# A fused attention and mixture-of-experts kernel: one reordering on VectorE, one scaling moved, and matmuls without a reader taken out and put in

## The chip, the cores and the metric

The kernel runs on one core of a Trainium2 chip, in one launch. The metric is the device time of that core in microseconds (us), lower is better; three runs of the kernel before gave 444.23, 445.5 and 446.46, the median is 445.5.

## What is computed

A pre-norm transformer block on 32 sequences of 256 tokens with 128 channels, all float32. With `LN` a layer norm without weights:

```
x1  = x  + attention(LN(x))
out = x1 + experts(LN(x1))
```

The attention has 16 heads of 8 channels. Token 0 of each sequence attends to all 256 tokens (the global part). Of the other 255, two windows of 32 tokens (starting at tokens 1 and 129) attend within themselves (the local part); all other tokens get zero context, so for them the attention is the output bias. The experts are a gated network: gate logits over 8 experts, the best two are taken, softmax over their two logits weighs them, and each expert computes `(silu(h w0) * (h w1)) wo` with 256 hidden channels.

## The kernel before, in words

**Tiles and stages.** The 8192 tokens are 16 tiles of 512 (two sequences each). The first stage, up to about 200 us, works through the tiles in a software pipeline of 17 steps `s` = 0 to 16 (`NT` = 16). The second stage runs 140 blocks of 128 rows each, 70 for the lower-numbered expert of each token and 70 for the other; rows were sorted by expert in DRAM before (GpSimd scatters them by index, `scatter`, L365), and each block loads its expert's weights by a number from a table. In step `s` the pipeline does the projections and scores of tile `s`, the softmax and context of tile `s-1`, the output projection and x1 of tile `s-2`, and the gate of tile `s-3`.

**Order.** There is no planner: each engine has one queue, written out by hand as a loop over `s`, and the engines meet through semaphores. What stands first in an engine's queue and waits holds up all behind it.

- VectorE, step `s`: `window_scores(s-1)` (L702 on, a maximum per row of the local scores, L704, and the subtraction, L706), `normalise2(s-3)` (L693 on: four instructions L696 that write the normalised rows of x1, one for each 128 tokens), `global_context(s-2)` (L746, L749), `global_scores(s-1)` (L713 to L717), `classes` in steps where a batch of tiles ends (5, 7, 9, 11, 13, 15, 16), `turn_window_probs(s-1)` (L722), `turn_global_probs(s-1)` (L727, L730), `add_attention(s-2)` (L754), `statistics2(s-2)` (L656 to L689), `window_context(s-1)`, `places` in the steps that have `classes`, `top_two(s-3)` (L760, L763).
- TensorE, step `s`: `turn_x1(s)`, `project_out(s-2)`, `project_qk(s)`, `window_context(s-1)` (L1058), ranks, `score_experts(s-3)` with one filler per 128 tokens, `project_v(s)`, `turn_global_probs(s-1)` (L1049), `score_windows(s)` (L1031), `mix_global(s-1)` (L1071), `fold_keys(s)`, `turn_context`, `project_mix` (L1078), `score_global(s)` (L1040), `turn_x2(s-2)` (L1107, four transposes of the rows that `normalise2` wrote).
- ScalarE: among others the exponentials, `keep_pgT` (copies the turned global probabilities, L542), `keep_x2T` (L553), and in the second stage `split_x` (x_hi, L578).
- GpSimd, step `s`: `spread_q_first`, `scale1` (L348, L350), from step 8 to 15 `rest_weights` (L370, a 128x512 subtraction), `scatter` of four times 128 rows, `scale2(s-2)` (L355: the factor that `normalise2` needs).

**Fillers.** `keep_busy(bank, n)` (L994) issues `n` bf16 matmuls of 512 columns whose result nobody reads. They stand in steps 0 and 1 at five places, in `score_experts` (368 columns), and at the head of `turn_x2`: two in steps 2 to 15 (for all tiles but the last two), six in step 16. The last tile's `turn_x2` has none.

**Global probabilities.** The exponentials of the 64 global rows (two sequences of 32 rows, 16 of them heads) are in `pg`, unnormalised. VectorE takes the reciprocal of their sums and writes a 64x64 diagonal matrix of them, `grec_diag` (L730). TensorE multiplies `pg` with that matrix (L1049), which turns and scales in one matmul; in float32 a matmul runs as two passes, so two matmuls are four.

**Hand-over.** After step 16 TensorE starts `turn_x(0)`, the transpose of block 0, which waits for the block's load (SyncE, after the first table of VectorE, L865, and the scatters). `up(0)` follows behind `project_out(15)` and `score_experts(14)`.

Of the kernel before, what the change touches and what calls it, by code (L numbers as in the profile page):

```python
# [5 lines left out]
def preln_attention_moe_kernel(  # L6
# [21 lines left out]
    ALU = mybir.AluOpType  # L28
# [3 lines left out]
    NSEQ, SEQ, E = x.shape  # L32
# [4 lines left out]
    P = 128  # L37
# [3 lines left out]
    NT = NTOK // TOK  # L41
    NC = NTOK // P
    NS = TOK // SEQ
# [54 lines left out]
    with ctx:  # L98
        def sb(name, shape, dt=fp32):
            return ctx.enter_context(nc.sbuf_tensor(name, shape, dt))  # L100
# [44 lines left out]
        ctx_rec, ctx_rows = sb("ctx_rec", [P, HG, 4]), sb("ctx_rows", [P, E])  # L145
        U = sb("U", [P, NS * GR])
        gmax, gtop, gshift, gsum, grec = (sb(n, [NS * GR, 1]) for n in ("gmax", "gtop", "gshift", "gsum", "grec"))
        pg, grec_diag = sb("pg", [NS * GR, SEQ]), sb("grec_diag", [NS * GR, NS * GR])
        pgT = sb("pgT", [P, 2, NS * GR])
        gmix = sb("gmix", [P, NS * GR])  # L150
        zmask, zctx = sb("zmask", [P, NS, GR]), sb("zctx", [P, NS])
# [46 lines left out]
        def xt_bank(b):  # L198
# [11 lines left out]
         V_done, v_heads_ready, q_glob_ready, U_done, U_ready) = (  # L210
            sem(n) for n in ("stats1_ready", "scale1_ready", "xn1_ready", "T1_done", "xT_ready", "QK_done",
                             "q_first_ready", "qk_ready", "V_done", "v_heads_ready", "q_glob_ready", "U_done", "U_ready"))
        (S_done, G_done, ws_ready, gshift_ready, wp_ready, pg_ready, wpT_ready, diag_ready, PGT_done, pgT_ready,
         CT_done, rows_ready, TR_done, C_ready, mix_done, gmix_ready, Z_done, zctx_ready, O_done, x1_ready) = (
            sem(n) for n in ("S_done", "G_done", "ws_ready", "gshift_ready", "wp_ready", "pg_ready", "wpT_ready",
                             "diag_ready", "PGT_done", "pgT_ready", "CT_done", "rows_ready", "TR_done", "C_ready", "mix_done", "gmix_ready",
                             "Z_done", "zctx_ready", "O_done", "x1_ready"))
        stats2_ready, scale2_ready, xn2_ready, T2_done, x2T_ready, LG_done, top_ready = (
            sem(n) for n in ("stats2_ready", "scale2_ready", "xn2_ready", "T2_done", "x2T_ready", "LG_done", "top_ready"))
# [17 lines left out]
        def has(t):  # L237
            return 0 <= t < NT
# [412 lines left out]
        def _(dve):  # L651
# [72 lines left out]
            def turn_global_probs(t):  # L724
                dve.wait_ge(pg_ready, t + 1)
                need(dve, PGT_done, t)
                v.reciprocal(grec[:], gsum[:])  # L727
                dve.drain()
                n = NS * GR
                v.tensor_scalar(grec_diag[:], ident[0:n, 0:n], grec[:, 0:1], None, ALU.mult).then_inc(diag_ready, 1)  # L730

            def window_context(t):
                dve.wait_ge(CT_done, t + 1)
# [173 lines left out]
                    last.then_inc(wv_ready, 1)  # L907
            split_bias()
            for s in range(NT + 1):
                if has(s - 1):  # L910
                    window_scores(s - 1)
                if has(s - 3):
                    normalise2(s - 3)
                if s == 2:
                    dve.wait_ge(pool_consts, 1)
                if has(s - 2):
                    global_context(s - 2)
                if has(s - 1):
                    global_scores(s - 1)
                m = batch_ending(s - 4)  # L920
                if m is not None:
                    classes(m)
                if has(s - 1):
                    turn_window_probs(s - 1)
                    turn_global_probs(s - 1)
# [62 lines left out]
        def _(pe):  # L988
            mm = nc.tensor.matmul

            def keep_busy(bank, n, first=0):

                for i in range(n):
                    mm(F[:, bank, first:TOK], ones_b[:], filler[:, first:TOK], start=True, stop=True)  # L994
# [47 lines left out]
                last.then_inc(G_done, 1)  # L1042

            def turn_global_probs(t):
                pe.wait_ge(pg_ready, t + 1)
                pe.wait_ge(diag_ready, t + 1)
                n = NS * GR
                for c in range(SEQ // P):
                    last = mm(F[:, 3, SEQ + c * n:SEQ + (c + 1) * n], pg[:, c * P:(c + 1) * P], grec_diag[:], start=True, stop=True)  # L1049
                last.then_inc(PGT_done, 1)  # L1050

            def window_context(t):
# [39 lines left out]
            def turn_x2(t):  # L1092
# [10 lines left out]
                if t < NT - 1:  # L1103
                    keep_busy(6, 2 if t < NT - 2 else 6)
# [128 lines left out]
            for s in range(NT + 1):  # L1233
# [5 lines left out]
                if has(s - 2):  # L1239
                    project_out(s - 2)  # L1240
                keep_busy(7, idle)
                if has(s):
                    project_qk(s)
                if has(s - 1):
# [5 lines left out]
                    score_experts(s - 3, 1)  # L1250
                if has(s):
                    project_v(s)
                if has(s - 1):
                    turn_global_probs(s - 1)
                keep_busy(7, idle)
                if has(s):
                    score_windows(s)
                if has(s - 1):
# [71 lines left out]
```

## Time and profile before

| | |
|---|---|
| median of three runs | 445.5 us |
| the profiled execution | 444.95 us |
| its span, first to last instruction | 443.2 us |
| TensorE busy | 417.2 us (94%) |
| VectorE busy | 307.7 us (69%) |
| ScalarE busy | 255.7 us (58%) |
| GpSimd busy | 256.5 us (58%) |
| mean granted TensorE clock | 0.987 of full |

The busy share is an average over both stages. TensorE's matmuls overlap, so its busy time is an upper bound of what it needs. In the rows of the trace PE is TensorE's matmul, PEld its weight load, DVE VectorE, ACT ScalarE, POOL GpSimd, SP SyncE.

### The profile page before, as it was taken

To read this page: it belongs to the slowest core of one execution; us is meant where nothing else is said; L and a number is where in the kernel's file an instruction comes from. 1 tells how busy PE (TensorE), PEld (TensorE's weight loads), DVE (VectorE), ACT (ScalarE), POOL (GpSimd) and SP (SyncE) were. 2 spreads that over 40 slices of the span, in tenths; PEclk is the share of its full clock that TensorE was granted. 3 is DMA by queue.
4 is the path that set the end of the run, shared out by engine and by line. 5 is a ranking of instruction groups with operands and counts; after the bars stand their busy time and mean duration, and the time that the engine had idled before them with its cause. 6 is when DMAs were issued, how large, how long until landed. Compare 5 with 4: busy or idle time off the path is not lost.

```text
span 443.2 us, 13092 instructions
## 1 busy us (share of the span) xinstructions
PE 417.2 (94%) x3676; PEld 340.4 (77%) x3676; DVE 307.7 (69%) x1436; ACT 255.7 (58%) x820; POOL 256.5 (58%) x319
## 2 busy tenths in 40 slices
PE   7889999999999999897999899999999999999993
PEld 3568887877777778765877677888888888888882
DVE  5468989898989898866677767556555555555552
ACT  3867777777677767414544444555555555555551
POOL 5033215576777767553677765566666666666565
PEclk9999999999999999979999999999999999999997
DMA  5935001111111111136345776765544444444310
GB/s 158 248 101 211 2 1 51 50 50 51 50 50 40 51 46 53 63 92 201 110 133 154 237 231 189 201 205 179 166 125 122 139 128 132 127 127 138 107 43 17
DMA packets 43727, 50.74 MB, mean 114 GB/s; under 512 B 7030, under 2 KB 38010, under 8 KB 43658
## 3 DMA queue, kind: packets, MB, share of 16 engines
q1 hardware_dynamic: 34986, 28.66, 24.3%
q0 software_dynamic: 8672, 21.25, 13.5%
q8 instruction: 32, 0.52, 0.5%
q14 instruction: 37, 0.30, 0.2%
HBM read 26.25 MB, written 24.82 MB: 115 GB/s over the span
## 4 chain that ended last, share of the span: by engine, by line
PE 51%; DVE 18%; issue 12%; DVEq 6%; POOL 4%; ACT 3%; SPq 2%; DMA 2%; POOLq 1%; ACTq 0%
PE F L1223 11%; PE F L1200 7%; PE F L1202 6%; PE F L1201 6%; PE F L1213 5%; PE F L1172 3%; DVE XP L696 3%; POOL out_dram L376 3%; DVE stats L656 2%; PE F L994 2%; PE F L1031 2%; DVE wmax L704 2%; DVEq L748 2%; DVE top_no L763 1%; DVEq L714 1%
## 5 line engine op out<-in xcount | busy, mean ns | idle before, releaser
L573 ACT ACTIVATE sil<-F 128x256 f32<-128x256 f32 x140 | 53.8, 384 | 109.9 <-PE F L1202 109.9
L883 DVE TENSOR_TENSOR hid<-sil,F 128x256 f32<-128x256 f32 x140 | 58.8, 420 | 79.8 <-ACT sil L573 79.8
L376 POOL DMA_INDIRECT high_rows<-xg x70 | 68.3, 975 | 41.1 <-issue 23.7
L1223 PE MATMUL F<-W,hT 128*128 x560 | 89.6, 283 | 1.5 <-ACT hT L583 0.9
L376 POOL DMA_INDIRECT out_dram<-xg x70 | 67.9, 970 | 39.6 <-issue 28.3
L1223 PEld LDWEIGHTS F<-W,hT 128*128 128x128 f32 x560 | 73.3, 191 | 3.9 <-issue 2.3
L365 POOL DMA_INDIRECT low_rows<-XP,dst x64 | 64.5, 1008 | 19.7 <-issue 18.4
L1200 PE MATMUL F<-W,x_hi 128*128 x140 | 67.5, 482 | 0.1
L1202 PE MATMUL F<-W,x_lo 128*128 x140 | 55.3, 395 | 0.0
L583 ACT ACTIVATE hT<-F 128x256 f32<-128x256 f32 x140 | 54.6, 390 | 1.3 <-PE F L1213 1.3
L1201 PE MATMUL F<-W,x_hi 128*128 x140 | 55.1, 394 | 0.0
L1213 PE MATMUL F<-ident,hid 128*128 128x128 f32 x280 | 53.6, 273 | 0.0
L355 POOL TENSOR_TENSOR rstd<-var,half_power 128x4 f32<-128x4 f32 x16 | 16.5, 1031 | 61.5 <-DVE var L689 61.5
L894 DVE SCALAR_TENSOR_TENSOR xg<-F,xg 128x128 f32<-128x128 f32 x140 | 47.9, 342 | 3.8 <-PE F L1223 3.3
L1172 PE MATMUL F<-ident,xg 128*128 128x128 f32 x140 | 38.7, 277 | 5.3 <-DVE x_lo L887 2.7
L887 DVE TENSOR_TENSOR x_lo<-F,x_hi 128x128 fp32r<-128x128 f32 x140 | 39.7, 283 | 5.3 <-ACT x_hi L578 5.3
L1213 PEld LDWEIGHTS F<-ident,hid 128*128 128x128 f32 x280 | 34.4, 141 | 10.5
L994 PE MATMUL F<-filler,ones_b 128*128 128x512 bf16 (+1 forms) x131 | 40.7, 383 | 1.7 <-DVE ones_b L898 1.7
L578 ACT ACTIVATE x_hi<-F 128x128 fp32r<-128x128 f32 x140 | 38.1, 272 | 4.1 <-PE F L1172 4.0
L1172 PEld LDWEIGHTS F<-ident,xg 128*128 128x128 f32 x140 | 19.8, 142 | 17.5 <-issue 8.1
L656 DVE BATCH_NORM_STATS2 stats<-XP 128x6 f32<-128x128 f32 x128 | 27.7, 278 | 4.2 <-DMA XP<-_attn_hidden_states_dram 2.6
L1200 PEld LDWEIGHTS F<-W,x_hi 128*128 128x128 f32 x140 | 26.7, 191 | 5.2 <-issue 2.8
(197 smaller groups left out, 815.1 us busy)
## 6 DMA issues: line engine op xcount, KB each, us to landing
xg<-low_rows SPq DMA_DIRECT2D x70, 130.0 KB, 2.6
xg<-high_rows SPq DMA_DIRECT2D x70, 130.0 KB, 2.1
XP<-_attn_hidden_states_dram SPq DMA_DIRECT2D x16, 256.0 KB, 5.2
W_in<-in_L_ffn_w_kernel_dram SPq DMA_DIRECT2D x2, 1024.0 KB, 8.0
low_rows<-pad_rows SPq DMA_DIRECT2D x9, 130.0 KB, 1.9
high_rows<-pad_rows SPq DMA_DIRECT2D x9, 130.0 KB, 2.3
high_rows<-xg POOLq DMA_INDIRECT x70, 2.8
out_dram<-xg POOLq DMA_INDIRECT x70, 2.3
```

The costliest lines, as they stand in the source:

```text
L365: g.indirect_dma_start(rows[0], bass.IndirectOffsetOnAxis(ap=dst[:, c:c + 1], axis=0), XP[:, c], None, bounds_check=NROWS - 1, oob_is_err= ...
L376: g.indirect_dma_start(to, bass.IndirectOffsetOnAxis(ap=xg[:, q, col:col + 1].bitcast(u32), axis=0), src, None, bounds_check=last, oob_is_ ...
L573: s_.activation(sil[:, b % NUP], up_bank(b)[:, 0:H], ACT.Silu).then_inc(sil_ready, 1)
L583: s_.activation(hT[:, b % 2], ht_bank(b)[:, 0:H], ACT.Copy).then_inc(hT_ready, 1)
L883: v.tensor_tensor(hid[:, b % NUP], sil[:, b % NUP], up_bank(b)[:, H:2 * H], ALU.mult).then_inc(hid_ready, 1)
L994: mm(F[:, bank, first:TOK], ones_b[:], filler[:, first:TOK], start=True, stop=True)
L1172: nc.tensor.transpose(xt_bank(b)[:, 0:P], xg[:, q, XN:XN + E], ident[:]).then_inc(XT_done, 1)
L1200: mm(up_bank(b), x_hi[:, b % NUP], hi, start=True, stop=False)
L1201: mm(up_bank(b), x_hi[:, b % NUP], lo, start=False, stop=False)
L1202: mm(up_bank(b), x_lo[:, b % NUP], hi, start=False, stop=True).then_inc(UP_done, 1)
L1213: last = nc.tensor.transpose(ht_bank(b)[:, c * P:(c + 1) * P], hid[:, b % NUP, c * P:(c + 1) * P], ident[:])
L1223: last = mm(Y[:, 0:E], hT[:, b % 2, c * P:(c + 1) * P], w2_[:, bass.ds(expert * (HC * E) + c * E, E)], start=(c == 0), stop=(c == HC - 1))
```

## The change

Four things change. `normalise2(s-3)` stands ahead of `window_scores(s-1)` in VectorE's step. `grec_diag` is gone: VectorE multiplies `pg` itself, in place, by the reciprocals (64x256), and TensorE turns `pg` by two transposes. `turn_x2` has fillers only for tile 14 (six, in step 16). In step 16 there are nine fillers in bank 0: four in front of `window_context`, two in front of `turn_global_probs`, three behind it.

```
--- before.py
+++ after.py
@@ -145,7 +145,7 @@
         ctx_rec, ctx_rows = sb("ctx_rec", [P, HG, 4]), sb("ctx_rows", [P, E])
         U = sb("U", [P, NS * GR])
         gmax, gtop, gshift, gsum, grec = (sb(n, [NS * GR, 1]) for n in ("gmax", "gtop", "gshift", "gsum", "grec"))
-        pg, grec_diag = sb("pg", [NS * GR, SEQ]), sb("grec_diag", [NS * GR, NS * GR])
+        pg = sb("pg", [NS * GR, SEQ])
         pgT = sb("pgT", [P, 2, NS * GR])
         gmix = sb("gmix", [P, NS * GR])
         zmask, zctx = sb("zmask", [P, NS, GR]), sb("zctx", [P, NS])
@@ -210,10 +210,10 @@
          V_done, v_heads_ready, q_glob_ready, U_done, U_ready) = (
             sem(n) for n in ("stats1_ready", "scale1_ready", "xn1_ready", "T1_done", "xT_ready", "QK_done",
                              "q_first_ready", "qk_ready", "V_done", "v_heads_ready", "q_glob_ready", "U_done", "U_ready"))
-        (S_done, G_done, ws_ready, gshift_ready, wp_ready, pg_ready, wpT_ready, diag_ready, PGT_done, pgT_ready,
+        (S_done, G_done, ws_ready, gshift_ready, wp_ready, pg_ready, wpT_ready, pg_even, PGT_done, pgT_ready,
          CT_done, rows_ready, TR_done, C_ready, mix_done, gmix_ready, Z_done, zctx_ready, O_done, x1_ready) = (
             sem(n) for n in ("S_done", "G_done", "ws_ready", "gshift_ready", "wp_ready", "pg_ready", "wpT_ready",
-                             "diag_ready", "PGT_done", "pgT_ready", "CT_done", "rows_ready", "TR_done", "C_ready", "mix_done", "gmix_ready",
+                             "pg_even", "PGT_done", "pgT_ready", "CT_done", "rows_ready", "TR_done", "C_ready", "mix_done", "gmix_ready",
                              "Z_done", "zctx_ready", "O_done", "x1_ready"))
         stats2_ready, scale2_ready, xn2_ready, T2_done, x2T_ready, LG_done, top_ready = (
             sem(n) for n in ("stats2_ready", "scale2_ready", "xn2_ready", "T2_done", "x2T_ready", "LG_done", "top_ready"))
@@ -726,8 +726,7 @@
                 need(dve, PGT_done, t)
                 v.reciprocal(grec[:], gsum[:])
                 dve.drain()
-                n = NS * GR
-                v.tensor_scalar(grec_diag[:], ident[0:n, 0:n], grec[:, 0:1], None, ALU.mult).then_inc(diag_ready, 1)
+                v.tensor_scalar(pg[:], pg[:], grec[:, 0:1], None, ALU.mult).then_inc(pg_even, 1)
 
             def window_context(t):
                 dve.wait_ge(CT_done, t + 1)
@@ -907,10 +906,10 @@
                     last.then_inc(wv_ready, 1)
             split_bias()
             for s in range(NT + 1):
+                if has(s - 3):
+                    normalise2(s - 3)
                 if has(s - 1):
                     window_scores(s - 1)
-                if has(s - 3):
-                    normalise2(s - 3)
                 if s == 2:
                     dve.wait_ge(pool_consts, 1)
                 if has(s - 2):
@@ -1042,11 +1041,10 @@
                 last.then_inc(G_done, 1)
 
             def turn_global_probs(t):
-                pe.wait_ge(pg_ready, t + 1)
-                pe.wait_ge(diag_ready, t + 1)
+                pe.wait_ge(pg_even, t + 1)
                 n = NS * GR
                 for c in range(SEQ // P):
-                    last = mm(F[:, 3, SEQ + c * n:SEQ + (c + 1) * n], pg[:, c * P:(c + 1) * P], grec_diag[:], start=True, stop=True)
+                    last = nc.tensor.transpose(F[:, 3, SEQ + c * n:SEQ + (c + 1) * n], pg[:, c * P:(c + 1) * P], ident[0:n, 0:n])
                 last.then_inc(PGT_done, 1)
 
             def window_context(t):
@@ -1100,8 +1098,8 @@
                     pe.wait_ge(table_ready, 1)
                 if t == 0:
                     pe.wait_ge(bias_ready, 1)
-                if t < NT - 1:
-                    keep_busy(6, 2 if t < NT - 2 else 6)
+                if t == NT - 2:
+                    keep_busy(6, 6)
                 pe.wait_ge(xn2_ready, t + 1)
                 for j in range(NB):
                     last = nc.tensor.transpose(F[:, 6, j * P:(j + 1) * P], XP[:, t * NB + j, XN:XN + E], ident[:])
@@ -1239,6 +1237,9 @@
                 if has(s - 2):
                     project_out(s - 2)
                 keep_busy(7, idle)
+                if s == NT:
+
+                    keep_busy(0, 4)
                 if has(s):
                     project_qk(s)
                 if has(s - 1):
@@ -1250,9 +1251,13 @@
                     score_experts(s - 3, 1)
                 if has(s):
                     project_v(s)
+                if s == NT:
+                    keep_busy(0, 2)
                 if has(s - 1):
                     turn_global_probs(s - 1)
                 keep_busy(7, idle)
+                if s == NT:
+                    keep_busy(0, 3)
                 if has(s):
                     score_windows(s)
                 if has(s - 1):
```

## Rows read from the trace of the kernel before

**Rows 1.** Busy time of the steps' stretch; columns as the first line says

```profile
core 0: us, PE busy (x) PEld busy (x) DVE busy (x) ACT busy (x) POOL busy (x), PEclk, DMA share, GB/s
30.00:184.00 154.00, 148.02 (x1858) 123.27 (x1859) 135.94 (x739) 113.64 (x332) 86.15 (x104) 1.00 0.17 58
```

**Rows 2.** Waits from 30 to 200 us: who for whom, us, times, longest

```profile
DVE wmax L704 <- PE F L1031: 3.4, 6, 1.0
...
PE F L1107 <- DVE XP L696: 3.3, 9, 0.7
PE F L1058 <- DVE wpT L722: 1.6, 2, 1.2
```

**Rows 3.** VectorE's timeline (start, us, [idle before]); last row L696's min/median/max ns

```profile
34.80 0.69 DVE L704 TENSOR_REDUCE wmax<-F 128x16 f32<-128x512 f32 x1 [0.98 <-PE F L1031]
...
101.44 0.69 DVE L704 TENSOR_REDUCE wmax<-F 128x16 f32<-128x512 f32 x1 [0.56 <-PE F L1031]
...
102.81 1.57 DVE L696 SCALAR_TENSOR_TENSOR XP<-XP,mv,rstd 128x128 f32<-128x128 f32 x4
...
114.08 0.67 DVE L704 TENSOR_REDUCE wmax<-F 128x16 f32<-128x512 f32 x1
...
115.43 1.22 DVE L696 SCALAR_TENSOR_TENSOR XP<-XP,mv,rstd 128x128 f32<-128x128 f32 x4
...
L696 DVE SCALAR_TENSOR_TENSOR XP<-XP,mv,rstd x12: 339/342/779, 102.8 to 127.2; 128x128 f32<-128x128 f32 x12
```

**Rows 4.** Timeline: GpSimd's scale for x1's rows (two steps), VectorE's last index

```profile
33.23 1.02 POOL L355 TENSOR_TENSOR rstd<-var,half_power 128x4 f32<-128x4 f32 x1 [5.86 <-DVE var L689]
...
122.41 1.04 POOL L355 TENSOR_TENSOR rstd<-var,half_power 128x4 f32<-128x4 f32 x1 [1.52 <-DVE var L689]
...
123.86 0.16 DVE L763 FIND_INDEX8 top_no<-top,F 128x8 uint32<-128x8 f32 x1
```

**Rows 5.** GpSimd's timeline in the steps at 101.44 and 114.08

```profile
102.18 1.27 POOL L370 TENSOR_TENSOR W<-W_in,W 128x512 fp32r<-128x512 f32 x1
...
114.43 1.27 POOL L370 TENSOR_TENSOR W<-W_in,W 128x512 fp32r<-128x512 f32 x1
115.88 1.18 POOL L365 DMA_INDIRECT low_rows<-XP,dst  x1 [0.17 <-issue]
117.36 0.97 POOL L365 DMA_INDIRECT low_rows<-XP,dst  x1 [0.30 <-issue]
```

**Rows 6.** VectorE's timeline: multiplications by a scalar of three widths

```profile
130.80 0.25 DVE L730 TENSOR_SCALAR grec_diag<-ident,grec 64x64 f32<-64x64 f32 x1
...
181.96 0.25 DVE L849 TENSOR_SCALAR Z<-count_f,exp_col 8x96 f32<-8x96 f32 x1
182.14 0.20 DVE L850 TENSOR_SCALAR vals<-exp_col 8x1 f32<-8x1 f32 x1
```

**Rows 7.** TensorE's timeline in the step at 114.08: the mix and the fillers

```profile
113.33 0.98 PE L1071 MATMUL F<-pgT,xn 128*128 128x32 f32 x8
...
115.75 0.61 PE L994 MATMUL F<-filler,ones_b 128*128 128x512 bf16 x2
```

**Rows 8.** Busy time and clock (behind POOL's) in stretches of 2 us

```profile
12.00:14.00 2.00, 0.49 (x3) 0.32 (x3) 0.86 (x4) 2.00 (x7) 0.14 (x1) 1.00 1.18 304
188.00:190.00 2.00, 1.33 (x38) 1.21 (x39) 1.83 (x6) 0.14 (x2) 0.00 (x0) 1.00 0.00 0
192.00:194.00 2.00, 1.63 (x10) 1.49 (x10) 1.70 (x18) 0.28 (x1) 1.50 (x3) 0.73 0.00 0
198.00:200.00 2.00, 1.27 (x6) 0.87 (x4) 0.03 (x1) 0.91 (x4) 1.67 (x2) 0.56 0.92 262
```

**Rows 9.** Chain that ended last, in step 16; SyncE's load; the page's landing time

```profile
191.86 0.60 PE F L1049 x4
...
192.81 1.84 PE F L1071 x8
...
195.64 2.56 PE F L994 x6
...
199.76 0.18 ACT x_hi L578
...
195.04 10.91 SPq L305 DMA_DIRECT2D xg<-low_rows  x16
...
xg<-low_rows SPq DMA_DIRECT2D x70, 130.0 KB, 2.6
```

More of the change, by code:

```diff
@@ L147, in preln_attention_moe_kernel @@
         gmax, gtop, gshift, gsum, grec = (sb(n, [NS * GR, 1]) for n in ("gmax", "gtop", "gshift", "gsum", "grec"))
-        pg, grec_diag = sb("pg", [NS * GR, SEQ]), sb("grec_diag", [NS * GR, NS * GR])
+        pg = sb("pg", [NS * GR, SEQ])
         pgT = sb("pgT", [P, 2, NS * GR])
@@ L212, in preln_attention_moe_kernel @@
                              "q_first_ready", "qk_ready", "V_done", "v_heads_ready", "q_glob_ready", "U_done", "U_ready"))
-        (S_done, G_done, ws_ready, gshift_ready, wp_ready, pg_ready, wpT_ready, diag_ready, PGT_done, pgT_ready,
+        (S_done, G_done, ws_ready, gshift_ready, wp_ready, pg_ready, wpT_ready, pg_even, PGT_done, pgT_ready,
          CT_done, rows_ready, TR_done, C_ready, mix_done, gmix_ready, Z_done, zctx_ready, O_done, x1_ready) = (
             sem(n) for n in ("S_done", "G_done", "ws_ready", "gshift_ready", "wp_ready", "pg_ready", "wpT_ready",
-                             "diag_ready", "PGT_done", "pgT_ready", "CT_done", "rows_ready", "TR_done", "C_ready", "mix_done", "gmix_ready",
+                             "pg_even", "PGT_done", "pgT_ready", "CT_done", "rows_ready", "TR_done", "C_ready", "mix_done", "gmix_ready",
                              "Z_done", "zctx_ready", "O_done", "x1_ready"))
@@ L728, in turn_global_probs @@
                 dve.drain()
-                n = NS * GR
-                v.tensor_scalar(grec_diag[:], ident[0:n, 0:n], grec[:, 0:1], None, ALU.mult).then_inc(diag_ready, 1)
+                v.tensor_scalar(pg[:], pg[:], grec[:, 0:1], None, ALU.mult).then_inc(pg_even, 1)
             def window_context(t):
@@ L909, in _ @@
             for s in range(NT + 1):
+                if has(s - 3):
+                    normalise2(s - 3)
                 if has(s - 1):
                     window_scores(s - 1)
-                if has(s - 3):
-                    normalise2(s - 3)
                 if s == 2:
@@ L1044, in turn_global_probs @@
             def turn_global_probs(t):
-                pe.wait_ge(pg_ready, t + 1)
-                pe.wait_ge(diag_ready, t + 1)
+                pe.wait_ge(pg_even, t + 1)
                 n = NS * GR
                 for c in range(SEQ // P):
-                    last = mm(F[:, 3, SEQ + c * n:SEQ + (c + 1) * n], pg[:, c * P:(c + 1) * P], grec_diag[:], start=True, stop=True)
+                    last = nc.tensor.transpose(F[:, 3, SEQ + c * n:SEQ + (c + 1) * n], pg[:, c * P:(c + 1) * P], ident[0:n, 0:n])
                 last.then_inc(PGT_done, 1)
@@ L1102, in turn_x2 @@
                     pe.wait_ge(bias_ready, 1)
-                if t < NT - 1:
-                    keep_busy(6, 2 if t < NT - 2 else 6)
+                if t == NT - 2:
+                    keep_busy(6, 6)
                 pe.wait_ge(xn2_ready, t + 1)
@@ L1241, in _ @@
                 keep_busy(7, idle)
+                if s == NT:
+                    keep_busy(0, 4)
                 if has(s):
@@ L1252, in _ @@
                     project_v(s)
+                if s == NT:
+                    keep_busy(0, 2)
                 if has(s - 1):
@@ L1255, in _ @@
                 keep_busy(7, idle)
+                if s == NT:
+                    keep_busy(0, 3)
                 if has(s):
```

## The prediction

> **What bounds the kernel now.** The change touches the attention steps and the hand-over to the expert blocks, so the first view is the busy time by stage: in the 154 us from 30 to 184 us TensorE is busy for 148.0 and VectorE for 135.9, at a granted clock of 1.00 [rows 1]. Both look full, and TensorE's matmuls are pipelined, so busy time alone names neither. The view of the waits does. From 30 to 200 us VectorE waits for another engine in almost one place only: six times for the window scores, 3.4 us in all, the longest 1.0 [rows 2]. TensorE waits for VectorE's rows of x1 nine times and twice for the turned probabilities [rows 2]. So VectorE's queue sets the pace of a step, and TensorE runs beside it with slack. The timeline agrees: the step that begins at 101.44 came after 0.56 us of idle, the next at 114.08 after none [rows 3]. The 12.6 us between them hold `classes` and `places`; such steps are long, those without about 10.5 us.
>
> The profiled execution took 444.95 us, 1.75 us more than its span, and lies 0.55 us below the median of 445.5. The sum is made against 444.95 and its difference carried to the median.
>
> **Part 1, x1's rows in front of the local scores: the waits.** `normalise2` no longer stands behind the wait for the scores, so it fills that wait. The six are 0.98 (the longest), four of 0.56 and one of 0.23 us; the first and one of the four stand in [rows 3]. The later five, 2.47 us, go whole: GpSimd's scale for these rows is ready at 122.41 + 1.04 = 123.45, and VectorE's last instruction of that step starts at 123.86 [rows 4]. At the first the scale is ready only at 33.23 + 1.02 = 34.25 [rows 4]; the four instructions are 0.26 us apart, so the first reduction starts at 35.30 instead of 34.80, and what follows starts without the 1.05 us of rows behind it: 0.5 us gained. Together **-3.0 us**; bounds 0 (each wait replaced by one on the scale) and -3.4.
>
> **Part 1, what the rows now stand beside.** The first of the four took 0.78 us at 102.81 where 0.34 is usual, and ended at 103.59, 0.14 us after GpSimd's 512-column subtraction (`rest_weights`, 102.18 + 1.27 = 103.45) [rows 3, 5]. At 115.43 the overlap with it (114.43 to 115.70) was 0.27 us, and the four took 1.22; without any they take 1.57 - 0.44 = 1.13 [rows 3, 5]. So these instructions, with two operands in SBUF, stand still while GpSimd's tensor instruction runs. The Trainium skill, SBUF — State Buffer, section "SBUF: two separate sides", has a rule that speaks against the change: the port pair of the two engines is locked for a whole instruction, and the loser blocks. The trace agrees (0.44 us lost of 0.64 overlapped; a port shared in halves would have cost 0.32). The page does not say who goes first when both queue, which decides between my forecast (445.4) and rival A (440.4).
>
> GpSimd's subtraction runs in steps 8 to 15. Before, the excess over 1.13 us was 0.44 in steps 9, 11 and 13 and 0.06 to 0.09 in the other five, 1.7 in all. Now in 9, 11 and 13 the rows run from 0.56 us ahead of the old first reduction (100.88 to 102.0 for the step at 101.44) and are done before the subtraction: no excess. In the other five they start where the first reduction did, as at 114.08, and the subtraction comes at 114.43, amid the four. If it gets the port between two of them, at about 114.65, it holds it for 1.2 us; two instructions follow, and the last ends near 116.25 instead of 115.20: 1.0 us each, 5.0 in all. If VectorE keeps the port through its four, nothing. For the former speaks GpSimd's scatter right behind: with x1's rows beside it, it takes 1.18 us instead of 0.97 [rows 5], less than the 0.26 of one VectorE instruction though two more were to come, so GpSimd got in between. I take 5.0 - 1.7 = **+3.3 us**; bounds -1.7 and +4.6 (5 x 1.27 - 1.7).
>
> **Part 2, probabilities scaled on VectorE.** A 64x64 instruction (0.25 us) becomes 64x256. In the same kind, 96 columns took 0.25 and 1 column 0.20 [rows 6], 0.5 ns a column, so 192 more cost 0.10 us. The upper end is the 512-column reduction (0.69 [rows 3]) less the 64-column one (0.25) over 448 columns, 1.0 ns each: 0.19; the lower is nothing. I take 0.10, from the nearest in kind. In steps 1 and 2 the wait for the scores hides it; in steps 3 to 16 it is on VectorE's path: 14 x 0.10 = **+1.4 us**, bounds 0 and +2.7. TensorE's four passes (0.60 us) become two, 0.30 less per step, hidden behind VectorE except in the last. The new wait of TensorE, on the scaled probabilities, ends some 3 us before its place in the queue comes up (the scaling stands in front of `add_attention`, TensorE's use behind `project_v`): nobody is late.
>
> **Part 3, no fillers in front of x1's transposes.** Two matmuls less in 13 steps, 0.21 us each at full clock. They ran while TensorE waited for the rows anyway: 115.75 to 116.36, with idle behind them [rows 7, 2]. Worth nothing. The transposes now run at once; next late is `project_out`, on the global context, which comes from the same place of VectorE's queue as before. TensorE then idles there about a microsecond per step with nothing to fill it.
>
> **Part 4, fillers in the last step (16).** The granted clock's mean is 0.73 in 192 to 194 us and 0.56 in 198 to 200, which puts the fall to half (1.2 GHz) at 192.9 and the rise at 199.8 [rows 8]. The chain there is TensorE's: turned probabilities 0.60, the mix 1.84, six fillers 2.56, then transposes, x2T, and the first block's x_hi at 199.76 [rows 9]. Suppose the nine new fillers hold the clock at 1.00. Four (0.85) lie in the wait for the turned probabilities, 1.2 us [rows 2]. Two add 0.43. Transposes instead of four matmuls save 0.30. Three (0.64) stand over a gap of 0.35 (192.46 to 192.81): +0.30. The mix falls to 0.98 [rows 7], -0.86; the six fillers halve, -1.28. The project and the transposes around them, in the 0.99 and 1.56 us before and behind the six, give some 0.5. Sum -2.2. But the first block also needs its load: issued 0.8 us behind the table (195.04) and landing 2.6 us later at the page's median [rows 9], that is 197.6; with the transpose's 0.3 it puts x_hi at 197.9 instead of 199.7. I take **-1.8 us**, bounds -2.2 and, if the clock falls as before, +1.1 (rival C).
>
> **Sum:** -3.0 + 3.3 + 1.4 - 1.8 = -0.1. The profiled time becomes 444.85, the median **445.4 us**: no change. The expert blocks are untouched and pass on what they get.
>
> **Rivals.**
> A, VectorE keeps the port through its four, or the subtraction slips behind them. Then the second half of part 1 is -1.7 instead of +3.3, and the sum -5.1: 440.4. For it: the four overlap (0.34 long, 0.26 apart), so the port may never be seen free. Against it: the scatter's 0.21 us.
>
> B, on the other side: the clock falls inside the steps. What is taken away are the long matmuls between the scores and `project_out`; transposes, an idle microsecond and short matmuls are left. For it: the fall at 192.9 came some 3 us after 2 us (188 to 190) with TensorE busy for 1.33. Against it: at 12 to 14 us it was busy for 0.49 of 2.00 and the clock stayed at 1.00 [rows 8]. A fall like the one before lasts 6.8 us, in which matmuls take twice as long, 3.4 us at most; VectorE now reaches the scores 1.1 to 1.7 us after they are ready, which hides that much, so 2 us per fall. From two falls on the kernel is slower; three give 451.
>
> C, the new fillers don't hold the clock in step 16. Then +0.43 - 0.30, and three at 0.43 over the gap of 0.35, +0.94: +1.1 in place of -1.8, so 448.3.
>
> **How the numbers follow.** Forecast 0.45, A 0.33, B 0.12, C 0.10. Half a per cent, 2.2 us, is about what a measurement here can tell from no change. Faster: A, and a tenth of the forecast's case, 0.37. Slower: B, over half of C, a tenth of the forecast's case, 0.22. Same: 0.41. The range goes from A to C, 440.3 to 448.3; the likeliest case alone has 443.5 to 447.
>
> **What would show it.** No wait for the window scores from step 3 on. The rows of x1 at some 2.1 us in steps 8, 10, 12, 14 and 15 and at 1.13 in the others (A: 1.13 everywhere). The scaling at about 0.34 us. A clock of 1.00 through 200 us and the first x_hi 1.8 us earlier against the steps' end. The prediction is wrong if the clock is below 1.00 between 30 and 184 us, or if steps get longer while the rows of x1 take 1.13.

## The result, and the profile after

The changed kernel took 450.99 us in the median (449.61 to 453.11), against 445.42 for the kernel before on the same chip: a ratio of 1.0103, 95% interval 1.0066 to 1.014. It is slower by 1%, outside the forecast range (440.3 to 448.3). The profiled execution took 449.61 us with a span of 447.9 (before: 444.95 and 443.2).

The forecast's mechanisms came. The first view is VectorE's timeline of the changed kernel (start, us, idle and releaser in brackets) in step 9, whose reduction started at 101.44 before, and step 10, at 114.08 before [rows 3]:

```profile
100.72 1.12 DVE L696 SCALAR_TENSOR_TENSOR XP<-XP,mv,rstd 128x128 f32<-128x128 f32 x4
101.76 0.68 DVE L704 TENSOR_REDUCE wmax<-F 128x16 f32<-128x512 f32 x1
...
113.19 2.14 DVE L696 SCALAR_TENSOR_TENSOR XP<-XP,mv,rstd 128x128 f32<-128x128 f32 x4
115.24 0.68 DVE L704 TENSOR_REDUCE wmax<-F 128x16 f32<-128x512 f32 x1
```

and GpSimd's in step 10:

```profile
111.92 1.01 POOL L348 TENSOR_TENSOR rstd<-var,half_power 128x4 f32<-128x4 f32 x1
...
113.55 1.36 POOL L370 TENSOR_TENSOR W<-W_in,W 128x512 fp32r<-128x512 f32 x1
```

The reduction follows the rows with no wait. In step 9 the four take 1.12 us; in step 10 the subtraction (113.55 to 114.91) gets in between them and they end at 115.33, 0.42 us after it. The slow set takes 2.13 or 2.14 us in steps 8, 10, 12, 14 and 15, the five named. A scaling takes 0.34. The rows of tile 14, the last but one, start at 195.87 us instead of 194.17: the steps are 1.70 us longer, the same as the forecast's -3.0 + 3.3 + 1.4. That it is the same to a tenth is partly luck, since the steps also hold a fall of the clock (below) that stood in no term.

What the forecast had valued at nothing also shows. These are TensorE's waits, 30 to 200 us, of the changed kernel (who for whom, us in total, times, longest), where x1's rows had 3.3 us in nine waits, 0.7 at most [rows 2]:

```profile
PE F L1105 <- DVE XP L696: 5.6, 6, 1.3
PE F L1084 <- DVE C L748: 5.3, 7, 1.2
```

One of these waits, in TensorE's timeline, with the windows around it (the clock stands behind POOL's column):

```profile
159.93 0.63 PE L1039 MATMUL F<-xT,U 128*32 128x256 f32 x4
161.74 1.09 PE L1105 MATMUL F<-ident,XP 128*128 128x128 f32 x4 [1.19 <-DVE XP L696]
162.62 1.06 PE L999 MATMUL F<-ident,xn 128*128 128x128 f32 x4
```

```profile
158.00:160.00 2.00, 2.00 (x20) 1.78 (x20) 1.85 (x18) 0.99 (x4) 1.53 (x4) 1.00 0.00 0
160.00:162.00 2.00, 0.81 (x7) 0.36 (x7) 2.00 (x4) 1.73 (x5) 1.83 (x2) 0.84 0.00 0
162.00:164.00 2.00, 2.00 (x10) 1.69 (x10) 1.71 (x6) 0.63 (x1) 1.50 (x2) 0.50 0.18 67
164.00:166.00 2.00, 2.00 (x14) 1.72 (x12) 1.90 (x5) 1.59 (x5) 1.58 (x2) 0.81 0.36 131
```

TensorE idles for 1.19 us where the two fillers used to run, and within that idle the clock drops to half (1.2 GHz), for about 3.4 us. The half-clock time of a stretch is read like this throughout: (1 - clock) x 2 x the window's length, summed over its windows; here 0.64 + 2.00 + 0.76 = 3.4. Such a stretch at half clock is called a fall. Before, no window from 30 to 184 us lay below 1.00.

The hand-over, on TensorE and on SyncE, with three of its windows:

```profile
189.14 0.81 PE L993 MATMUL F<-filler,ones_b 128*128 128x512 bf16 x3
...
194.77 0.97 PE L1069 MATMUL F<-pgT,xn 128*128 128x32 f32 x8
...
196.33 1.46 PE L993 MATMUL F<-filler,ones_b 128*128 128x512 bf16 x6
...
199.77 0.33 PE L1170 MATMUL F<-ident,xg 128*128 128x128 f32 x1 [1.54 <-DMA xg<-low_rows]
...
203.59 0.48 PE L1198 MATMUL F<-W,x_hi 128*128 x1
```

```profile
196.74 7.46 SPq L305 DMA_DIRECT2D xg<-low_rows  x12
```

```profile
188.00:190.00 2.00, 1.90 (x12) 1.18 (x12) 1.60 (x10) 1.21 (x5) 0.02 (x1) 1.00 0.19 67
192.00:194.00 2.00, 1.93 (x18) 1.44 (x16) 1.70 (x13) 0.00 (x0) 0.98 (x1) 1.00 0.00 0
198.00:200.00 2.00, 0.46 (x4) 0.14 (x1) 0.55 (x5) 0.67 (x2) 1.52 (x2) 1.00 0.90 246
```

The clock holds (against 0.73 and 0.56 in the last two [rows 8]) and the mix takes 0.97 us instead of 1.84 [rows 9]. The load sets the end, as forecast: issued at 196.74, waited for until 199.77, 3.0 us later; the forecast had 2.6. From the start of tile 14's rows to the first expert matmul (L1198) it is 7.72 us; before, 8.95 (194.17 to 203.12). So 1.2 us came back, not 1.8.

The larger part of the loss in these two profiles lies where the diff touches nothing. From the first expert matmul to the span's end it is 244.3 us, against 240.1. In the changed kernel's trace TensorE waits there for the load of expert block 32:

```profile
264.19 0.48 PE L1170 MATMUL F<-ident,xg 128*128 128x128 f32 x1 [2.85 <-DMA xg<-low_rows]
```

```profile
255.00:260.00 5.00, 4.90 (x32) 3.63 (x31) 3.37 (x15) 2.58 (x9) 3.78 (x5) 1.00 0.80 243
260.00:265.00 5.00, 2.15 (x14) 1.52 (x13) 2.06 (x11) 0.83 (x3) 2.33 (x3) 0.87 0.52 160
265.00:270.00 5.00, 5.00 (x30) 4.11 (x30) 2.65 (x12) 1.82 (x7) 1.62 (x2) 0.78 0.82 230
```

The clock falls behind the gap. The kernel before has such a gap too, and no fall:

```profile
250.00:255.00 5.00, 3.15 (x23) 2.30 (x21) 3.29 (x15) 1.87 (x7) 3.80 (x4) 1.00 0.78 231
255.00:260.00 5.00, 4.74 (x31) 3.72 (x31) 3.10 (x13) 2.39 (x8) 3.89 (x4) 1.00 0.60 200
```

### The profile page after: what moved, and what is told of

The parts are those of the page before. It is cut to its first block, busy times and chain, and to the rows that moved or that the text cites. A ratio compares the mean times of both kernels' runs of the same rounds, so it can differ in the third digit from the quotient of the medians.

```text
span 447.9 us, 12982 instructions
## 1 busy us (share of the span) xinstructions
PE 408.5 (91%) x3621; PEld 334.0 (75%) x3625; DVE 311.9 (70%) x1436; ACT 257.5 (57%) x820; POOL 257.2 (57%) x319
## 4 chain that ended last, share of the span: by engine, by line
PE 39%; DVE 23%; issue 14%; DVEq 9%; POOL 5%; DMA 3%; SPq 2%; ACT 2%; POOLq 1%; ACTq 0%
PE F L1221 11%; PE F L1198 7%; PE F L1200 5%; PE F L1199 5%; PE F L1211 5%; DVE stats L656 4%; DVE XP L696 4%; PE F L1170 3%; POOL out_dram L376 3%; DVEq L681 2%; DVE top_no L762 2%; DVEq L747 2%; DVE mv L660 2%; DVE wmax L704 2%; DMA xg<-low_rows 1%
## 5 line engine op out<-in xcount | busy, mean ns | idle before, releaser
L1198 PE MATMUL F<-W,x_hi 128*128 x140 | 67.8, 484 | 0.4 <-issue 0.2
L993 PE MATMUL F<-filler,ones_b 128*128 128x368 bf16 (+1 forms) x108 | 32.0, 362 | 2.1 <-DVE ones_b L897 1.7
L1198 PEld LDWEIGHTS F<-W,x_hi 128*128 128x128 f32 x140 | 26.8, 191 | 5.3 <-issue 3.0
L656 DVE BATCH_NORM_STATS2 stats<-XP 128x6 f32<-128x128 f32 x128 | 27.7, 277 | 4.3 <-DMA XP<-_attn_hidden_states_dram 2.7
```

The lines of the kernel that those rows point to most:

```text
L1198: mm(up_bank(b), x_hi[:, b % NUP], hi, start=True, stop=False)
```

## The experiments

Each profile below is cut at two points: the end of tile 14's rows of x1 ("steps' end"), and the first expert matmul; hand-over and expert stage are the two stretches behind. The last column has the half-clock time, in us, from 30 to 184 us, from there to the first expert matmul, and from the first expert matmul on. "Changed" is the changed kernel, profiled four times; a single profile is one execution.

| kernel (profile) | steps' end | hand-over | expert stage | half clock: steps, hand-over, stage |
|---|---|---|---|---|
| before | 195.3 | 7.8 | 240.1 | 0, 6.8, 0 |
| before, second profile | 195.3 | 10.5 | 240.9 | 0, 13.6, 0 |
| before, third profile | 195.5 | 9.1 | 240.2 | 0, 10.2, 0 |
| changed | 197.0 | 6.6 | 244.3 | 3.4, 0, 3.4 |
| after_again (changed) | 200.4 | 6.7 | 244.0 | 17.1, 0, 6.9 |
| changed, third profile | 198.1 | 8.9 | 242.7 | 10.2, 3.2, 3.6 |
| changed, fourth profile | 198.1 | 8.1 | 242.5 | 10.2, 2.7, 4.2 |
| move_alone | 195.9 | 9.2 | 239.6 | 0, 10.2, 0 |
| last_alone | 195.2 | 7.8 | 241.9 | 0, 2.9, 3.9 |
| nofill_alone | 200.4 | 8.3 | 241.1 | 10.3, 6.8, 0 |
| scale_alone | 197.1 | 7.9 | 244.0 | 3.4, 3.4, 3.4 |
| scale_with_matmuls | 196.4 | 7.6 | 240.2 | 0, 6.8, 0 |
| changed_with_fillers | 196.8 | 8.2 | 243.3 | 0, 3.4, 3.4 |
| changed_with_matmuls | 198.2 | 8.2 | 240.9 | 6.8, 3.4, 0 |
| changed_gap_filled | 197.2 | 6.5 | 241.4 | 3.4, 0, 0 |
| changed_pads_earlier | 197.1 | 9.3 | 241.7 | 3.4, 5.8, 7.8 |
| move_and_last_step | 195.9 | 8.2 | 241.4 | 0, 3.4, 3.4 |
| move_sub_behind | 195.8 | 9.1 | 241.8 | 0, 13.7, 3.4 |
| move_sub_behind_last | 195.8 | 6.3 | 243.2 | 3.4, 0, 3.4 |
| best_guess | 194.2 | 6.1 | 241.6 | 0, 0, 0 |

Two things stand in this table. With fillers in front of x1's transposes (twelve profiles) ten have no fall in the steps and two have one; without them (the four of the changed kernel, nofill_alone, changed_with_matmuls, changed_gap_filled, changed_pads_earlier) each has one to four. And the expert stage is 239.6 to 241.6 us long (mean 240.7) in the nine profiles with no half clock in it, and 241.4 to 244.3 (mean 242.8) in the eleven with 3.4 to 7.8 us of it.

**The four parts, each by itself.** The changed kernel was run again beside them, as after_again.

> The changed kernel once more. In its first profile the attention steps ended 1.7 us later than before (the second normalisation of tile 14 at 195.87 against 194.17), the hand-over gave 1.2 us back (first expert matmul 203.59 against 203.12), and the expert stage from there to the end of the span took 244.3 us against 240.1. Theory 1 (GpSimd's port and the wider scaling cost the steps; the expert stage's 4.2 us are how the loads of blocks 24 to 32 happen to land): the steps again end near 195.9, the first expert matmul again near 203.6, but the expert stage differs from 244.3 by a microsecond or more; ratio 1.008 to 1.014. Theory 2 (the change also makes the expert stage longer, by the state in which it hands over): the expert stage is again 243.5 to 245.

Median 449.13 against 446.96, ratio 1.0059 [1.0023, 1.0096]; its profile has three falls of 3.4 us in the steps and one of 6.8. The loss repeats, smaller. Tile 14's rows start at 199.26 us, where theory 1 had 195.9, and the expert stage is 244.0 us, as theory 2 expected.

```diff
 for s in range(NT + 1):
+    if has(s - 3): normalise2(s - 3)
     if has(s - 1): window_scores(s - 1)
-    if has(s - 3): normalise2(s - 3)
```

> Only x1's rows in front of the local scores, everything else as before, fillers at their old places too. Theory 1: rows of x1 at 2.1 us in steps 8, 10, 12, 14, 15 and 1.13 in the others; steps end 0.3 us later than before (-3.0 + 3.3), tile 14's rows near 194.5, the clock still falls in the last step, first expert matmul near 203.4; ratio 0.999 to 1.004. Theory 2, if the move is what lengthens the expert stage: ratio 1.008 or more with first expert matmul below 204.

447.87, ratio 1.0023 [0.9988, 1.0058]. The steps' end moves by 0.6 us, start of tile 14's rows 194.17 to 194.75 (forecast +0.3). Part 1 is sized right. The first expert matmul comes at 205.05 us, 1.7 later than expected, with 10.2 us of half clock in the last step against 6.8 in the first profile of the kernel before.

Part 4 alone (the nine fillers added in step 16, as in the change's diff):

> Only the nine fillers in the last step. Theory 1: the clock holds at 1.00 from 185 to 205 us and the first expert matmul comes 1.0 to 1.5 us earlier than 203.12, bounded by the landing of the first block's load; the expert stage passes it on: ratio 0.996 to 0.999. Theory 2, if the earlier hand-over is what lengthens the expert stage: the expert stage grows by what was gained or more (242 us or longer), ratio 1.000 to 1.008. If the clock falls as before: first expert matmul about 204.2, ratio 1.001 to 1.003.

444.74, ratio 0.9967 [0.9932, 1.0003]. The clock holds to 200 us, then falls until 207, over the first expert matmul, which comes at 202.99 us: in this profile 0.1 us is gained and not the 1.0 to 1.5 of theory 1.

Part 3 alone:

```diff
-if t < NT - 1: keep_busy(6, 2 if t < NT - 2 else 6)
+if t == NT - 2: keep_busy(6, 6)
```

> Only the two fillers per step in front of x1's transposes left out (13 steps); the order on VectorE as before. Theory 1: no step changes, tile 14's rows near 194.2, ratio 0.998 to 1.002. Rival B of the prediction (the clock falls inside the steps without them): the granted clock is below 1.00 somewhere between 30 and 184 us, each fall costing up to 2 us, ratio 1.004 or more. The changed kernel's first profile had one such fall, 3.4 us at half clock in step 14.

452.71, ratio **1.0146 [1.0097, 1.0194]**, the largest of all, from the part that the forecast valued at nothing. TensorE waits for x1's rows 14 times, 12.4 us in all, before [rows 2] nine times and 3.3. In this kernel's trace (TensorE, and windows):

```profile
93.19 0.62 PE L1040 MATMUL F<-xT,U 128*32 128x256 f32 x4
95.14 1.09 PE L1107 MATMUL F<-ident,XP 128*128 128x128 f32 x4 [1.33 <-DVE XP L696]
```

```profile
94.00:96.00 2.00, 0.86 (x4) 0.89 (x5) 1.82 (x8) 1.20 (x4) 1.53 (x3) 0.75 0.03 12
96.00:98.00 2.00, 2.00 (x11) 1.84 (x10) 1.23 (x4) 1.45 (x5) 1.66 (x2) 0.50 0.37 123
```

An idle of 1.33 us, and the clock is at half when TensorE starts again. Three such falls lie in its steps, which end 5.1 us later. Step by step, x1's rows start at most 0.1 us later than before up to the first fall (70 us), and lose 1.3, 1.6 and 1.7 us over the three: 4.6 of the 5.1. In the changed kernel's order a fall costs less: tile 14's rows start at 195.66 us without one (changed_with_fillers), at 195.87, 196.01 and 196.06 with one, at 196.95 and 197.01 with three, so 0.2 to 0.5 us for each. The one of 6.8 us, in after_again from 34 to 42 us, cost some 2.3.

Part 2 alone:

```diff
-v.tensor_scalar(grec_diag[:], ident[0:n, 0:n], grec[:, 0:1], None, ALU.mult)
+v.tensor_scalar(pg[:], pg[:], grec[:, 0:1], None, ALU.mult)
-last = mm(F[...], pg[:, c * P:(c + 1) * P], grec_diag[:], start=True, stop=True)
+last = nc.tensor.transpose(F[...], pg[:, c * P:(c + 1) * P], ident[0:n, 0:n])
```

> Only the probabilities scaled on VectorE (64x256, then two transposes). Theory 1 (VectorE sets the pace, 0.10 us more per step): tile 14's rows 1.0 to 1.5 us later than 194.17, the instruction at 0.34 us, ratio 1.001 to 1.004. Rival (the 0.3 us that TensorE saves per step matter): rows earlier than 194.17, ratio below 1.

450.66, ratio 1.0071 [1.0038, 1.0103]: twice the forecast's 1.4 us and more. The steps' end moves by 1.8, with one fall in it; the expert stage is 4 us longer, again with a fall.

**Is it only the fillers of each step?** The changed kernel with `keep_busy(6, 2)` put back:

> The changed kernel with the two fillers per step put back in front of x1's transposes. Theory 1 (their loss lets the clock fall inside the steps and that is the larger part of the slowdown): granted clock 1.00 from 30 to 184 us, tile 14's rows at 195.9 (the 1.7 us of port and scaling remain), ratio to before 0.998 to 1.002, where the changed kernel had 1.006 to 1.010. Rival (the slowdown is VectorE's queue, the falls are hidden): ratio 1.006 or more.

451.21, ratio 1.0113 [1.0061, 1.0165]: missed. No fall is left in the steps, which end at 196.8, but this profile's stage is 243.3 us, and the ratio is that of the changed kernel or worse. This kernel is parts 1, 2 and 4. Parts 1 and 4 alone stand at 0.9981 (below), so part 2 costs 1.3% in their company, and taking out the fillers as well adds nothing that these intervals show. Falls in the steps are not the whole loss.

**The port.** Part 1 with `rest_weights` put behind the scatters of its step, ahead of `scale2`:

```diff
-if 8 <= s < 8 + NE: rest_weights(s - 8)
     ... scatter_tile(s - 6)
+if 8 <= s < 8 + NE: rest_weights(s - 8)
     if has(s - 2): scale2(s - 2)
```

> x1's rows in front of the local scores, and GpSimd's 512-column subtraction moved behind the step's four scatters, out of the rows' way; all else as before. Theory 1 (the port is what eats the gain): rows of x1 at 1.13 us in every step, tile 14's rows 4 to 5 us earlier than 194.17 (-3.0 - 1.7), ratio 0.988 to 0.995. Rival (VectorE then waits for something else, such as the scale of the rows, which stands behind the subtraction now): rows at 1.13 but a wait in front of them, ratio 0.996 or more.

446.5, ratio 0.9984 [0.9951, 1.0017]. x1's rows take 1.12 us everywhere, but the steps' end (195.8) is where part 1 alone has it. In two of the eight steps the collision had moved. VectorE, then GpSimd, in this kernel:

```profile
106.00 2.07 DVE L730 TENSOR_SCALAR grec_diag<-ident,grec 64x64 f32<-64x64 f32 x1
108.00 0.67 DVE L754 TENSOR_TENSOR XP<-XP,F 128x512 f32<-128x512 f32 x1
...
163.15 1.80 DVE L656 BATCH_NORM_STATS2 stats<-XP 128x6 f32<-128x128 f32 x8
...
174.20 1.58 DVE L730 TENSOR_SCALAR grec_diag<-ident,grec 64x64 f32<-64x64 f32 x1
```

```profile
105.74 0.97 POOL L365 DMA_INDIRECT low_rows<-XP,dst  x1 [0.30 <-issue]
106.73 1.29 POOL L370 TENSOR_TENSOR W<-W_in,W 128x512 fp32r<-128x512 f32 x1
...
163.69 1.28 POOL L370 TENSOR_TENSOR W<-W_in,W 128x512 fp32r<-128x512 f32 x1
...
174.44 1.29 POOL L370 TENSOR_TENSOR W<-W_in,W 128x512 fp32r<-128x512 f32 x1
```

A 64x64 instruction of 0.25 us [rows 6] takes 2.07: it starts under the scatter, finds the subtraction behind it, and ends 0.05 us after that. The same instruction takes 1.58 at 174.20. The two cost 3.2 us of the 5.0 that were to be won. In the other six steps the subtraction runs beside `statistics2` (L656), whose eight instructions take 1.80 us with it and without (two more rows show one such step). So the rows of tile 13 start at 182.11 us, against 183.75 with part 1 alone. Those 1.6 us are lost again in the last step, to the clock, which is at half there from 187.0 us: best_guess (below) stands at 182.07 too, has no fall, and ends its steps at 194.2. The rival's wait in front of the rows did not come: it is 0.5 us, once, in both.

> As the one before, with the nine fillers in the last step. Theory 1: adds what the fillers gave alone (2 us in the median), ratio 0.984 to 0.992. Rival (the first block's load sets the hand-over, the fillers only move the clock's fall into the first expert blocks, as in their run alone, half clock at 200 to 207 us): no difference to the one before beyond 1 us.

With part 4 as well: 444.14, ratio 0.9935 [0.9903, 0.9967], faster than the kernel before and than the changed one. It is 2.4 us below the run without part 4, near theory 1's 2, with a ratio just above its range. The clock holds through the last step; the steps still end at 195.8, as this profile has a fall early on, from 36 to 39 us.

**The expert stage.** Two kernels act on the gap at block 32 in the changed kernel.

```diff
 def turn_x(b):
+    if b == 32:
+        pe.wait_ge(x_lo_ready, b)
+        keep_busy(3, 10, P)
     pe.wait_ge(xg_in[q], ...)
```

> The changed kernel with ten fillers of 384 columns in front of TensorE's transpose of expert block 32, the one that waited 2.85 us for its load in the changed kernel's profile, with the clock falling right behind it. Theory 1 (the expert stage's extra 4 us are that gap and the fall it brings): the clock stays at 1.00 from 255 to 280 us, the stage from the first expert matmul to the end of the span is about 240.5 us long instead of 243.3 to 244.3, and the ratio to the kernel before falls from 1.006-1.010 to 0.998-1.003. Theory 2 (the stage is longer for another reason and the fall is beside the point): no fall there, but the stage stays at 243 or more, ratio 1.005 or more.

In its trace, the fillers and the transpose behind them, and the windows:

```profile
261.26 0.98 PE L993 MATMUL F<-filler,ones_b 128*128 128x384 bf16 x5
263.22 0.33 PE L1173 MATMUL F<-ident,xg 128*128 128x128 f32 x1 [0.98 <-DMA xg<-low_rows]
```

```profile
260.00:265.00 5.00, 4.02 (x25) 2.55 (x24) 2.08 (x10) 0.98 (x3) 2.29 (x3) 1.00 0.71 201
265.00:270.00 5.00, 5.00 (x38) 4.06 (x37) 3.62 (x17) 2.49 (x9) 2.64 (x3) 1.00 0.76 228
```

The clock stays at 1.00 and the stage is 241.4 us, about what theory 1 expected of the profile (240.5). But over ten runs the median is 449.6, ratio 1.0089 [1.0054, 1.0125]: nothing that a measurement can tell was gained. The fall at block 32 is one of several that come and go.

> The changed kernel with the eight pad writes between the loads of blocks 20 to 27 instead of 24 to 31, so that the load of block 32 does not wait for the last of them. Theory 1 (the late load of block 32 opens the gap): block 32's transpose waits under 1 us instead of 2.85, no fall behind it, stage of 240.5 us, ratio 0.998-1.003. Theory 2 (all loads of these blocks are late, because the stores that free their slots land late): the wait moves to an earlier block, the fall stays, stage of 243 or more, ratio 1.005 or more.

(`PADS = (20, 48)` for `(24, 48)`.) 448.5, ratio 1.0067 [1.0043, 1.0091]. Block 32 no longer waits; block 24 does, for 1.54 us. The stage is 241.7 us although TensorE's first 8 us in it ran at half clock. Both theories got half: the fall behind block 32 went, the ratio did not.

**Transposes or matmuls.** Part 2 with `mm(F[...], pg[...], ident[0:n, 0:n], start=True, stop=True)`, four passes, in place of the transpose; first alone, then in the changed kernel.

> The kernel before with the probabilities scaled on VectorE, but with TensorE's four-pass fp32 multiplication by the identity kept in place of the transposes (part 2 without its change of TensorE's instructions). Theory 1 (the loss of part 2 is VectorE's wider instruction, 14 x 0.10 us, and the rest is falls of the clock that come and go): ratio 1.003-1.007 as with transposes. Theory 2 (the two-pass transposes leave TensorE less to do, and the clock falls more often): ratio 1.001-1.004, no fall from 30 to 184 us, and an expert stage of about 240 us instead of 244.

448.01, ratio 1.0055 [1.003, 1.008]. No fall in the steps, their end 1.1 us later, stage 240.2. The median is 2.6 us below that of the transposes; the intervals of the ratios overlap, so this run does not tell the two theories apart.

> The changed kernel with TensorE's four-pass multiplication by the identity in place of the transposes of the scaled probabilities. Theory 1 (the transposes make TensorE lighter and its clock fall more often, in the steps and behind the late load; part 2 alone lost 4.1 us with transposes and 1.6 with matmuls, medians against medians): ratio 1.002-1.006, at most one fall in the steps, stage 240.5-242. Theory 2 (the missing fillers are the cause of the falls and the transposes are nothing to it): ratio 1.006-1.011 as the changed kernel, one to five falls in the steps.

448.6, ratio 1.0047 [1.0018, 1.0077], against 1.0059 and 1.0103 with transposes. Two falls in the steps. The same direction, and again within the intervals.

> The kernel before with parts 1 and 4 alone: x1's rows in front of the scores and the nine fillers of the last step, with the fillers of each step kept and the probabilities not scaled. If parts 2 and 3 hold the whole loss, the ratio is 0.994-1.001 and no clock falls from 30 to 184 us; the steps are 0.3 to 0.6 us longer than before, as with the first part alone, and the hand-over 1.5 us shorter. If the loss is in the combination, 1.004 or more.

Parts 1 and 4 only: 445.15, ratio 0.9981 [0.9953, 1.0008], no fall in the steps. The loss sits in parts 2 and 3. How it is shared in the changed kernel is open: parts 1, 3 and 4 without part 2 were not run.

**Chance or cause.** The kernel before and the changed one were profiled twice more, one execution each. The third profile of the kernel before was expected as the second, the fourth of the changed one as the third.

> The kernel before, profiled a second time. Theory 1 (the changed kernel's longer expert stage is a matter of whether the clock falls behind a late load, and is not tied to the change): profiles of the kernel before show such falls at 255 to 275 us too in about half of the cases, with a stage of 242 to 244 us then. Theory 2 (it is tied to the change): no fall there, stage of 240 us. Both expect no or one fall of 3.4 us from 30 to 184 us, and half clock for 6.8 us or more in the last step.

> The changed kernel, profiled a third time. Theory 1: the stage is 240 to 244 us, shorter where the clock doesn't fall behind the late load of block 32. Theory 2: 243 us or more in each look. Both expect one to five falls of 3.4 us from 30 to 184 us, the last x1 row at 195.0 us plus some 0.8 us for each of them, and 1.00 from 184 to 200 us.

448.55 and 446.45 us for the kernel before, 451.41 and 450.43 changed. The kernel before has no fall in the steps in three profiles and no fall in its expert stage either; the changed one has, in each of four, one to four in the steps and one in the expert stage, or across its start. The stage is 240.1 to 240.9 against 242.5 to 244.3. Theory 1's expectation for the kernel before (a fall in half of the looks) missed; theory 2's "243 or more in each" missed too. The clock was to stay at 1.00 to 200 us in the changed kernel, and did, but fell at 203.6.

**A better version.** Part 1, the subtraction behind the scatters, part 4, and the pad writes at block 20:

> The kernel before with x1's rows in front of the scores, GpSimd's weight subtraction behind the scatters, the nine fillers of the last step and the pad writes at blocks 20 to 27: the best kernel so far (0.9935) plus the pads. If the late load of block 32 costs the stage what theory 1 says, its stage falls from 243.2 to about 240.5 us and the ratio to 0.985-0.990; if not, the ratio stays at 0.992-0.996.

443.43, ratio **0.9937 [0.9914, 0.9961]**, as without the pads, whose place gave nothing. Its windows have nothing below 1.00:

```profile
30.00:184.00 154.00, 145.08 (x1855) 124.27 (x1869) 138.10 (x743) 113.65 (x332) 87.19 (x105) 1.00 0.17 59
184.00:206.00 22.00, 17.95 (x143) 12.78 (x144) 15.49 (x91) 7.36 (x23) 10.96 (x12) 1.00 0.53 159
```

## Why the prediction was wrong, by its own steps

Over the profiles (three before, four changed) the steps' end moves by +3.0 us (195.4 to 198.4), the hand-over by -1.6 (9.1 to 7.6) and the expert stage by +3.0 (240.4 to 243.4), 4.4 in all.

**Right.** Part 1's waits and part 1's port: the five steps, the 2.1 us and the order of the engines came as written, and by itself it moved the steps' end by 0.6 where the sum says 0.3. Part 2's price on VectorE: 0.34 us each, and a steps' end 1.1 us later with matmuls (1.4 forecast). Without a fall (changed_with_fillers) tile 14's rows start 1.5 us later than before, 1.7 forecast. Part 4's mechanism, with the load as what is late next.

**Wrong: part 3, "worth nothing".** The fillers were priced as time that TensorE had to spare, and what they cover, an idle of up to 1.3 us, was seen; that this idle takes the clock down was left to rival B with a chance of 0.12. Part 3 alone costs 1.46%. B's price was near (2 us for a fall of 6.8): the one of 6.8 us cost 2.3, and a 3.4-us fall costs 1.3 to 1.7 in the old order and 0.2 to 0.5 in the new, where x1's rows hide part, as B argued. But the changed kernel with its fillers back is no faster (1.0113 against 1.0059 and 1.0103), so the 1.46% can't be carried over to the changed kernel as part 3's share. B was dismissed by one row, 12 to 14 us, busy for 0.49 of 2.00 at 1.00 [rows 8]: one window without a fall was taken for a rule, although the fall at 192.9 in the same trace stood behind a busier stretch.

**Wrong: "the expert blocks are untouched and pass on what they get".** Their code is untouched; their time is not. Some loads of blocks 23 to 32 land late in both kernels (2.1 to 2.5 us of waiting in TensorE's transposes before, 2.7 to 4.0 changed). All four profiles of the changed kernel have 3.4 to 6.9 us of half clock in the stage, the three of the kernel before none; between profiles with and without it lie 2.1 of the 3.0 us, and the filled gap took the stage from 244.3 to 241.4. This compares profiles, and the filled gap did not move the median. Why those loads are later in the changed kernel was not found.

**Mis-sized: part 4.** -1.8 was forecast; the profile gave -1.2. The load took 3.0 us instead of 2.6, which is most of the 0.6 missing; from x_hi to the first expert matmul it is 3.5 us in both kernels. In the third and fourth profiles the clock held to 203.6 us and then fell across the first expert matmul; there the hand-over is 8.9 and 8.1 us. That second fall stood in no case of the forecast.

**Wrong in size: part 2 carries more than VectorE's 1.4 us.** Added to parts 1 and 4 it moved the median from 445.15 to 451.21 us (0.9981 to 1.0113, each against the kernel before), where the sum had 1.4. The profiles show 0.9 us of it in the steps and 1.9 in the expert stage, both with one fall there; they are of the slowest run of the one and the fastest of the other, and the rest was not found. Alone, with transposes it lost 4.1 us between medians, with matmuls 1.6; so the 0.30 us per step of TensorE's work, "hidden behind VectorE", probably also kept the clock up. The intervals overlap, so this is argued and not shown.

**Across all runs.** The record has a mean granted clock and a span for 231 runs, hence a half-clock time for each. Within the kernels a microsecond more of half clock goes with 0.31 us more time (correlation 0.81). The changed kernel has 16.4 us of it (16 runs), the kernel before 12.5 (96 runs): 3.9 x 0.31 = 1.2 of the 3.4 us between their means (450.0 and 446.6). The other 2.2 are there at equal clock, near the +1.7 that the sum has without part 4. Read like this, what the forecast missed is mostly the clock: it was to give 1.8 us back and took 1.2. Part 3 alone has 24.5 us of half clock: 12.0 x 0.31 = 3.7 of its 6.1. This is a relation over runs and not an experiment. And it fails in one place: the changed kernel with its fillers put back has only 10.8 us of half clock, less than the kernel before, and is the slowest but one (mean 452.1). What makes it so stays open, and so does why the late loads are later.

## What to carry to other kernels

A matmul whose result nobody reads may still matter to the time, through the clock: before removing one, look at how long TensorE idles there without it, and price the removal at the time that half clock would cost behind it. Test it again in the company of the other changes: the fillers were worth 1.46% in the old kernel, and nothing that could be measured in the changed one. Where an instruction moves into the reach of another engine's port, find out next whom it will meet: the moved subtraction cost nothing beside the statistics in six steps, and 1.3 and 1.8 us beside a multiplication in the other two. Profile each kernel several times before reading a stage as longer, since single profiles differed by 1 to 3 us at unchanged code.

## What the runs showed of the hardware

- The granted clock fell from 2.4 to 1.2 GHz within an idle of TensorE of 1.19 us (from 160.55, changed) and of 1.33 us (from 93.81, part 3 alone), in steps where it was busy otherwise. The stretches at half clock in the table are 3.4 to 13.7 us long. A gap did not always bring one: 2.1 us of idle in the windows from 250 to 260 us of the kernel before had none.
- The port between VectorE and GpSimd goes to GpSimd between two of four overlapping VectorE instructions, each time that it queued (2.13 or 2.14 us in five steps). It also stops VectorE's multiplication by a scalar with one SBUF tensor (2.07 and 1.58 us instead of 0.25), so it isn't a matter of two SBUF tensors alone. It does not stop the statistics, with one SBUF tensor as well: eight take 1.80 us beside the subtraction (at 163.15) and without it. The Trainium skill, SBUF — State Buffer, section "SBUF: two separate sides", names single-input operations too where they run in a two-port mode. The trace can't show the mode; the 2.07 us agree with the blocking.
